# Second feed-forward stage, chunks 2 and 3: routing weights spread over partitions by transfers instead of by a product

**Profile.** The page is one execution under the profiler, slowest core; times in us unless marked ns, Lnnn a source line. Parts: engine busy times, 40 slices in busy tenths (PEclk is TensorE's granted clock), DMA queues, the critical chain, the costliest instruction groups (busy, mean ns, idle before and its releaser), DMA issues.

```text
span 467.0 us, 8510 instructions
## 1 busy us (share of the span) xinstructions
PE 434.7 (93%) x3064; PEld 235.6 (50%) x3064; DVE 367.0 (79%) x770; ACT 314.9 (67%) x628; POOL 175.1 (37%) x189
## 2 busy tenths in 40 slices
PE   1989999999995899999999999999898999999996
PEld 0656666676562423232323232333436777767673
DVE  2958777778869899999999999998537686877753
ACT  5364667675553788888888888888796555464543
POOL 5165555544562503030303131313213454454553
PEclk9999999999996899999999999999999999999999
DMA  8730000321562140302020200000000000000000
GB/s 250 155 72 12 0 3 0 109 72 38 182 232 89 51 134 3 93 2 92 2 93 2 92 2 3 3 2 2 0 2 0 2 0 1 1 25 22 1 22 23
DMA packets 21598, 22.07 MB, mean 47 GB/s; under 512 B 2962, under 2 KB 17170, under 8 KB 21556
## 3 DMA queue, kind: packets, MB, share of 16 engines
q1 hardware_dynamic: 21556, 21.53, 15.4%
HBM read 11.74 MB, written 9.44 MB: 45 GB/s over the span
## 4 chain that ended last, share of the span: by engine, by line
PE 73%; DVE 11%; ACT 6%; issue 4%; POOL 3%; DMA 1%; POOLq 0%; DVEq 0%; ACTq 0%
PE ps L1002 15%; PE ps L988 11%; PE ps L775 7%; PE ps L955 7%; PE ps L777 6%; PE ps L776 6%; PE ps L842 3%; ACT pr L751 3%; PE ps L823 3%; PE ps L836 3%; PE ps L837 3%; PE ps L965 2%; POOL hl L476 2%; PE ps L894 2%; DVE pr L1211 1%
## 5 line engine op out<-in xcount | busy, mean ns | idle before, releaser
L751 ACT ACTIVATE pr<-ps 128x512 f32<-128x512 f32 (+2 forms) x320 | 154.1, 570 | 28.0 <-PE ps L988 26.5
L476 POOL TENSOR_TENSOR hl<-pr,hh 128x512 fp32r<-128x512 f32 x79 | 102.1, 1294 | 95.1 <-ACT hh L576 95.0
L1298 DVE TENSOR_REDUCE m<-ps 128x2 f32<-128x1024 f32 (+1 forms) x96 | 108.2, 1172 | 2.6 <-PE ps L965 0.9
L1201 DVE TENSOR_TENSOR pr<-ps,pr 128x512 f32<-128x512 f32 x80 | 55.1, 689 | 54.2 <-ACT pr L546 43.6
L515 POOL TENSOR_SCALAR_AFFINE_SELECT pr<-pr 128x512 f32<-128x512 f32 x64 | 41.5, 661 | 141.7 <-ACT pr L751 141.7
L546 ACT ACTIVATE pr<-ps 128x512 f32<-128x512 f32 x80 | 47.7, 597 | 66.0 <-PE ps L777 65.3
L988 PE MATMUL ps<-Qs,Ks 50*128 50x512 bf16 (+3 forms) x384 | 83.7, 331 | 2.8 <-ACT pr L751 2.2
L1002 PE MATMUL ps<-pr,Vs 128*9 128x512 f32 (+3 forms) x768 | 80.0, 489 | 0.9 <-POOL pr L515 0.9
L955 PE MATMUL ps<-Ks,Qs 48*128 48x512 bf16 (+3 forms) x384 | 73.5, 339 | 6.5 <-DVE m L1298 4.6
L988 PEld LDWEIGHTS ps<-Qs,Ks 50*128 50x128 bf16 x384 | 25.4, 94 | 77.9 <-ACT pr L751 69.0
L1211 DVE TENSOR_TENSOR pr<-ps,pr 128x512 f32<-128x512 f32 x80 | 54.3, 681 | 1.5 <-PE ps L823 0.7
(11 more groups left out here) (134 smaller groups left out, 632.0 us busy)
## 6 DMA issues: line engine op xcount, KB each, us to landing
rows<-oT SPq DMA_DIRECT2D x48, 128.0 KB
Qs<-rows SPq DMA_DIRECT2D x16, 256.0 KB, 3.6
Ks<-rows SPq DMA_DIRECT2D x16, 256.0 KB, 4.2
rows<-pads SPq DMA_DIRECT2D x2, 1024.0 KB, 11.2
x<-in_x SPq DMA_DIRECT2D x1, 768.0 KB, 10.4
out_dram<-x SPq DMA_DIRECT2D x3, 256.0 KB, 2.3
oT<-in_w_gate SPq DMA_DIRECT2D x1, 640.0 KB, 5.3
oT<-in_w_up SPq DMA_DIRECT2D x1, 640.0 KB, 6.6
```

The lines of the kernel that those rows point to most:

```text
L476: pool.tensor_tensor(hl[:, g % 2, :], hidden(ffn_sems.index(s), g), hh[:, g % 2, :].bitcast(F32), ALU.subtract)\
L751: act.activation(pr[:, U % NPB, h:h + n, 0:w], ps[:, st_bank(i), 0:n * w].rearrange("k (h q) -> k h q", h=n), ACT.Exp)\
L1201: dve.tensor_tensor(su[:, g % 3, :], ps[:, U_BANKS[f % 2], :], sg[:, f % 2, :], ALU.mult).then_inc(s["su_done"], 1)
L1298: dve.reduce_max(old[:, pair:HQ:PAIRS], ps[:, banks[0]:banks[1] + 1, 0:w], AX.X).then_inc(a_done, 1)
```

**Old kernel.**

- time, median of 3 (lowest to highest): 469.38 us (469.17 to 472.07)
- profiled execution, its own time: 468.74 us
- its span: 467.0 us
- TensorE busy: 434.7 us (93% of the span)
- VectorE busy: 367.0 us (79%)
- ScalarE busy: 314.9 us (67%)
- GpSimd busy: 175.1 us (37%)
- TensorE's granted clock, mean: 0.985 of full speed
- chain of work that ended last: TensorE 73%, VectorE 11%, ScalarE 6%, issue 4%, GpSimd 3%

**Computes.**

```python
x = x + 0.5 * ffn(layernorm(x))
x = x + attn(layernorm(x))
x = x + 0.5 * ffn(layernorm(x))

def ffn(xt):
    gates = softmax(xt @ Wg.T)
    scores, inds = top_k(gates, 2)
    scores = scores / sum(scores)
    g = einsum('td,ehd->teh', xt, We_gate)
    u = einsum('td,ehd->teh', xt, We_up)
    y_all = einsum('teh,edh->ted', silu(g) * u, We_down)
    y = sum(take_along_axis(y_all, inds) * scores)
    shared = silu(xt @ Ws_gate.T) * (xt @ Ws_up.T) @ Ws_down.T
    return y + sigmoid(xt @ Wsg.T) * shared
```

**Patch.** In chunks 2 and 3 of the second stage the product with `sel`, the three bf16 parts and their turn are gone. The weights of a chunk are turned in f32 into rows (`turn_c`, four transposes), copied to SBUF (`evac_c`), stored to DRAM by one transfer of 17 rows, and loaded back by nine transfers that repeat each row over the 64 (or, for the shared expert, 128) partitions that need it: in pieces of 1, 1, 2 and 4 tiles, two transfers each, and one for the shared expert. They land in the attention's stacks, which are free by then. `times_u` leaves its product in the PSUM bank of up, and `times_c` multiplies that with the loaded tile. Up gets three banks in turn and gate two, since the bank of `weights` is free. To have the weights in time, the norm, logits and routing of chunks 2 and 3 move some tiles earlier, and chunk 2's out projection with them (its end from tile 9 to tile 7 of chunk 0); chunk 3's starts at tile 8 of chunk 0 and ends in tile 7 of chunk 1. The order of experts in the hidden tiles is changed so that a tile holds expert f and expert f+8.

```diff
+SPREAD_BANKS = (1, 2, 3)
+SPREAD = (2, 3)
+SPREAD_USES = (1,)
+PIECES = ((0, 1), (1, 2), (2, 4), (4, 8))
+OUT_TURNS = {(0, 0): (2, 0, 2), (0, 2): (2, 2, 2), (0, 8): (3, 0, 2), (1, 0): (3, 2, 1), (1, 2): (3, 3, 1)}
+OUT_NORMS = {(0, 1): (2, 0, 2), (0, 3): (2, 2, 2), (0, 9): (3, 0, 2), (1, 1): (3, 2, 1), (1, 3): (3, 3, 1)}
+OUT_BACK = {(0, 4): 2, (1, 4): 3}
+OUT_COPY = {(0, 5): 2, (1, 5): 3}
+OUT_PROJECT = {(0, 6): 2, (1, 6): 3}
+OUT_ADD = {(0, 7): 2, (1, 7): 3}
+STATS_AT = ({2: 5, 3: 1}, {2: 7, 3: 7})
+SHIFT_AT = ({2: 6, 3: 2}, {2: 8, 3: 8})
+NORM_AT = (8, 9)
+COPY_X, LOW_X, LOGITS, COPY_LOGITS, TURN_LOGITS = (0, 1), (0, 1), (1, 2), (2, 3), (2, 3)
+ROUTE, EXPERTS, TANH, WEIGH, TURN_C = (3, 4), (3, 5), (4, 5), (5, 6), (7, 8)
...
+            def spread_weights(use, c):
+
+                sp.wait_ge(ffn_sems[use]["cT_ready"], c + 1)
+                sp.dma_start(cd[use, c, :, :], lgT[:]).then_inc(c_stored[use], 16)
+                sp.wait_ge(c_stored[use], (c - SPREAD[0] + 1) * 16)
+                for i, (lo, hi) in enumerate(PIECES):
+                    for half in range(2):
+                        sp.dma_start(c_tiles(use, c, lo, hi)[half * MH:(half + 1) * MH, :, :].rearrange("p f t -> p (f t)"),
+                                     cd[use, c, half * (NF - 2) + lo:half * (NF - 2) + hi, :].rearrange("f t -> (f t)")
+                                     .unsqueeze(0).broadcast_to([MH, (hi - lo) * CH])).then_inc(c_spread[use][c - SPREAD[0]][i], 16)
+                sp.wait_ge(ffn_sems[use]["h_ready"], SPREAD[0] * NF)
+                sp.dma_start(c_tiles(use, c, NF - 2, NF - 1).rearrange("p f t -> p (f t)"),
+                             cd[use, c, E:E + 1, :].broadcast_to([P, CH])).then_inc(c_spread[use][c - SPREAD[0]][len(PIECES)], 16)
...
+                def evac_c(self, c):
+                    act.wait_ge(self.s["cT_psum"], c + 1)
+                    act.activation(lgT[:], ps[0:NR, FRONT_BANK, :], ACT.Copy).then_inc(self.s["cT_ready"], 1)
...
+                def turn_c(self, c):
+                    pe.wait_ge(self.s["cp_ready"], c + 1)
+                    for t in range(TC):
+                        ins = pe.transpose(ps[0:NR, FRONT_BANK, t * P:(t + 1) * P], cf[:, t, :], ident[:])
+                    ins.then_inc(self.s["cT_psum"], 1)
...
                 def up(self, c, f, between=lambda: None):
                     s, g = self.s, c * NF + f
-                    ge(pe, s["sg_ready"], g)
-                    self.product(ps[:, G_BANK, :], wgh[:, f, :], wgl[:, f, :], c).then_inc(s["g_psum"], 1)
+                    ge(pe, s["sg_ready"], g if g_bank(self.use, g) == g_bank(self.use, g - 1) else g - 1)
+                    self.product(ps[:, g_bank(self.use, g), :], wgh[:, f, :], wgl[:, f, :], c).then_inc(s["g_psum"], 1)
                     between()
-                    ge(pe, s["su_done"], g - 1)
-                    self.product(ps[:, U_BANKS[f % 2], :], wuh[:, f, :], wul[:, f, :], c).then_inc(s["u_psum"], 1)
+                    if spread(self.use, c) and g - SPREAD[0] * NF >= len(U_BANKS):
+                        pe.wait_ge(s["h_ready"], g - 2)
+                    else:
+                        ge(pe, s["su_done"], g - 1)
+                    self.product(ps[:, u_bank(self.use, g), :], wuh[:, f, :], wul[:, f, :], c).then_inc(s["u_psum"], 1)
...
                 def weights(self, g):
 
-                    if g < 0:
+                    if g < 0 or spread(self.use, g // NF):
                         return
...
                 def times_u(self, g):
...
+                    if spread(self.use, g // NF):
+                        u = ps[:, u_bank(self.use, g), :]
+                        dve.tensor_tensor(u, u, sg[:, f % 2, :], ALU.mult).then_inc(s["su_done"], 1)
+                        return
...
                 def times_c(self, g):
...
+                    if spread(self.use, g // NF):
+                        c = g // NF
+                        lo = min(f, NF - 2)
+                        if f < NF - 2:
+                            dve.wait_ge(c_spread[self.use][c - SPREAD[0]][piece_of(f)], 2 * 16)
+                        else:
+                            dve.wait_ge(c_spread[self.use][c - SPREAD[0]][len(PIECES)], 16)
+                        dve.tensor_tensor(hidden(self.use, g), ps[:, u_bank(self.use, g), :], c_tiles(self.use, c, lo, lo + 1)[:, 0, :],
+                                          ALU.mult).then_inc(s["h_ready"], 1)
+                        return
```

More of the change, by code:

```diff
@@ L143, in first_lag, with spread, piece_of, turned_bank @@
     return 1 if use == 0 and c == 0 else 0
+SPREAD = (2, 3)
+SPREAD_USES = (1,)
+PIECES = ((0, 1), (1, 2), (2, 4), (4, 8))
+def spread(use, c):
+    return use in SPREAD_USES and c in SPREAD
+def piece_of(f):
+    return next(i for i, (lo, hi) in enumerate(PIECES) if lo <= f < hi)
+def turned_bank(use, c):
+    return (SIDE_BANK, EXTRA_BANK)[use] if spread(use, c + 1) and not spread(use, c) else FRONT_BANK
+def u_bank(use, g):
+    if spread(use, g // NF):
+        return SPREAD_BANKS[(g - SPREAD[0] * NF) % len(SPREAD_BANKS)]
+    return U_BANKS[g % NF % 2]
+def g_bank(use, g):
+    first = SPREAD[0] * NF + (4 if use == 0 else 0)
+    extra_free = use in SPREAD_USES and g >= first and (use == 1 or g // NF == SPREAD[0])
+    return EXTRA_BANK if extra_free and g % 2 == 0 else G_BANK
+STATS_AT = ({2: 5, 3: 1}, {2: 7, 3: 7})
[3 more added lines that the diff above has]
+ROUTE, EXPERTS, TANH, WEIGH, TURN_C = (3, 4), (3, 5), (4, 5), (5, 6), (7, 8)
+def stats_at(use, c):
+    return STATS_AT[use][c + 2] if spread(use, c + 2) else 9
+def shift_at(use, c):
+    return SHIFT_AT[use][c + 2] if spread(use, c + 2) else -1
 def c_bank(use, g):
@@ L255, in macaron, with c_tiles @@
         TAIL = NCH * NF - 2
+        stacks4 = [v[:, 0:4].rearrange("p s c h t -> p (s c h t)").bitcast(F32).rearrange("p (f t) -> p f t", t=CH) for v in (Qs, Ks)]
+        stacks2 = [v[:, 4:6].rearrange("p s c h t -> p (s c h t)").bitcast(F32).rearrange("p (f t) -> p f t", t=CH) for v in (Qs, Ks)]
+        def c_tiles(use, c, lo, hi):
+            if lo == NF - 2:
+                return hid[:, 2 + c - SPREAD[0], :].unsqueeze(1)
+            if use == 1:
+                return stacks4[c - SPREAD[0]][:, lo:hi, :]
+            if c == SPREAD[0]:
+                return hid[:, 8 + lo:8 + hi, :]
+            return stacks2[lo // 4][:, lo % 4:(hi - 1) % 4 + 1, :]
         def hidden(use, g):
@@ L274, in macaron @@
         rows = nc.dram_tensor("rows", [2, B, CB, NQ, 2, GROUP, PAIRS, CH], BF16, kind="Internal").ap()
+        cd = nc.dram_tensor("cd", [2, NCH, NR, CH], F32, kind="Internal").ap()
         out_v = out.rearrange("(n p) d -> p n d", p=P)
@@ L306, in macaron @@
         ffn_sems = [{n: sem(f"{n}{k}") for n in FFN_SEMS} for k in range(2)]
+        c_stored = [sem(f"c_stored{k}") for k in range(2)]
+        c_spread = [[[sem(f"c_spread{k}{c}{i}") for i in range(len(PIECES) + 1)] for c in SPREAD] for k in range(2)]
         bqs_ready = sem("bqs_ready")
@@ L418, in _ @@
                     load_stack(1, N - 1, range(CB))
+            spread_weights(1, 2)
             for c in range(NCH - 1):
+                if c == NCH - 2:
+                    spread_weights(1, 3)
                 sp.wait_ge(ffn_sems[1]["y_added"], c + 1)
@@ L457, in _ @@
                                compare_op=ALU.not_equal, fill=1.0, base=0,
-                               pattern=[[-P // MH, E * MH // P], [-1, P // MH], [0, MH]], channel_multiplier=1)
+                               pattern=[[-1, E * MH // P], [-E * MH // P, P // MH], [0, MH]], channel_multiplier=1)
             step(pool.affine_select(out=sel[0:NR, E * MH // P:NF, :], in_=sel[0:NR, E * MH // P:NF, :],
@@ L492, in _ @@
                     low_h(s, c * NF + f - 2)
-                    if f == 0 and c + 1 < NCH:
+                    if f == 0 and c + 1 < NCH and not spread(0, c + 1):
                         front(s, c + 1)
+                    if f == shift_at(0, c):
+                        front(s, c + 2)
                     if c == 0 and f == 3:
@@ L521, in _ @@
                 for f in range(NF):
-                    if f == 0 and c + 1 < NCH:
+                    if f == 0 and c + 1 < NCH and not spread(1, c + 1):
                         front(s, c + 1)
+                    if f == shift_at(1, c):
+                        front(s, c + 2)
                     low_h(s, c * NF + f - 2)
@@ L545, in silu @@
                     ge(act, s["su_done"], g - 1)
-                    act.activation(sg[:, f % 2, :], ps[:, G_BANK, :], ACT.Silu).then_inc(s["sg_ready"], 1)
+                    act.activation(sg[:, f % 2, :], ps[:, g_bank(self.use, g), :], ACT.Silu).then_inc(s["sg_ready"], 1)
                 def norm(self, c):
@@ L556, in evac_lgT @@
                     act.wait_ge(self.s["lgT_psum"], c + 1)
+                    if spread(self.use, c - 1):
+                        act.wait_ge(c_stored[self.use], (c - SPREAD[0]) * 16)
```

(94 more changed lines are left out.)

**Predicted.** The prediction took chunks 2 and 3 to be bound by TensorE, busy 14.82 of 15 us at the end of chunk 2. It summed -4.6 - 1 + 1.8 = -3.8 us to 465.6 us, between 462.6 and 469.8.

**Outcome.** The edit hardly moved the run time (+0.49%).

The changed kernel takes 471.63 us (median of 12 runs, 470.63 to 474.74) against 469.77 us for the kernel before (12 runs beside them). The ratio is 1.0049, with a 95% interval of 1.003 to 1.0068: about half a per cent slower, where a gain of 3.8 us was forecast. The profiled execution has a span of 469.0 us.

A forecast was written before the change was run, and what follows sets the result against it.

The forecast's parts named there:

- The products: Chunks 2 and 3: one 0.23 us matmul with the 0/1 matrix leaves each of 20 tiles, saving 4.6 us, all on the path.
- 1 us back at the change of chunks: From chunk 2 to 3 TensorE's chain waits for the copied turned weights; about 0.5 us a chunk returns, 1 us in all.
- The transfers mostly hidden: Copy, store and first load take 4.5 to 6.5 us from tile 8; about three tiles, 6 to 7 us, mostly hide them.
- The late pieces and the fuller VectorE tiles in chunks 0 and 1: Later load pieces, 1 MB the largest, and VectorE tiles crowded by out projection and routing cost 1.8 us together.
- The strongest way to the other side: Nine transfers share the queue; each chunk's start and fourth tile wait some 3 us, 6 us for two chunks, giving 470.8 us.

**Why the prediction was wrong.**

**The main cause.** The change takes 4.6 us of products away and pays more for the rearrangement that makes room for it: moving the out projection, norms and routing earlier, with the weights still spread by the product, gave 476.23 us beside 469.34 us, 6.9 us more. The largest single part shown of that is a hold-up of VectorE by GpSimd at tile 8 of chunk 0, 2.15 us. The statistics of the norm of chunk 2 had moved to just ahead of it, from tile 9 to tile 7. Their end let both engines go at once: VectorE to its two products and the weights of chunk 1, GpSimd to a root and then to two subtractions of 512 columns (the low parts of two tiles' results), of which one had queued behind the root. Two VectorE instructions of 4 and 64 elements then took 1.25 and 1.28 us instead of 0.17 and 0.23 us, everything behind them on VectorE came 2.1 us later, and TensorE stood 2.03 us. With these two subtractions cut to one column the changed kernel took 468.3 us instead of 471.63 us, faster than the kernel before (ratio 0.997, 0.9951 to 0.9989); the same cut in the kernel before gained nothing (470.46 beside 469.77 us). The traces show it at the place (us from the first up product of tile 9 of chunk 0 to that of tile 1 of chunk 1):

| kernel | from | to | us |
|---|---|---|---|
| before | 377.07 | 383.02 | 5.95 |
| changed, the two subtractions cut short | 379.08 | 386.36 | 7.28 |
| changed, GpSimd's ready subtraction first | 379.34 | 387.74 | 8.40 |
| changed | 379.42 | 388.85 | 9.43 |
| the moves alone | 378.93 | 389.69 | 10.76 |

The Trainium skill's page "SBUF — State Buffer" has this in its section "Who interferes with whom": VectorE and GpSimd share a pair of SBUF ports under an exclusive lock, taken by a VectorE instruction with two SBUF inputs (against a GpSimd instruction that reads SBUF) or in a two-port mode, and the one that comes second blocks until the first has finished. The traces agree: the 64-element products and additions that were held have two inputs in SBUF and end within 0.1 us of GpSimd's subtraction, while VectorE's product of a PSUM and an SBUF operand, at 375.13 us, takes its usual 0.68 us beside one, and the search for the experts, whose instructions read a single array each, is not lengthened either (0.17 us). The held instruction of 4 elements has one SBUF input; that it ran in a two-port mode fits the page, but the trace does not name the mode.

Point by point:

- **The products, 20 x 0.23 = 4.6 us, all on the path: right.** A tile with no side work, late in chunk 3, takes 2.10 us instead of 2.32 us, 0.22 us less for each of 20; in the trace chunks 2 and 3 get 4.2 us back in all. The kernel with moves and transfers is 4.6 us faster than the one with the moves alone (471.63 and 476.23 us), but that these two figures meet so closely is partly luck: the two kernels also differ in the clock and in how the weights are turned.
- **1 us back at the change of chunks, for the wait on the turned weights: wrong.** There was little to get back: in the kernel before TensorE is busy 14.82 of the 15 us at the end of chunk 2. And the weights are turned in tile 8 now, where TensorE waits 1.06 us for them in chunk 2. By the trace it is the same hold-up, not tried by a run: a 64-element addition takes 1.31 us there beside a GpSimd subtraction of 1.27 us.
- **The transfers mostly hidden: right.** The copy took 0.57 us, the first load was issued 2.8 us after the store and landed about 3.0 us later, 6.4 us in all where 4.5 to 6.5 us were put. The large pieces took 7.7 and 8.5 us. VectorE waited 1.5 us for loads, TensorE not at all.
- **The late pieces and the fuller VectorE tiles in chunks 0 and 1, charged at 1.8 us together: the step that failed.** The prediction named the right place and gave no working for the size. TensorE waited for no piece; the moves cost 6.9 us. The charge counted work that crowds; what it left out is which instructions of VectorE and GpSimd would meet, and that one holds the other up. The kernel before showed this once: at the end of chunk 2 a VectorE instruction of 68 elements takes 1.21 us instead of 0.23 us beside a GpSimd subtraction.
- **The strongest way to the other side, loads that land late and cost 6 us, 470.8 us in all: it did not happen.** The time did come out on the other side, but not by that way; that 470.8 us lies near the measured 471.63 us is chance.

The run with the moves alone splits the measured 1.9 us into +6.9 us and -4.6 us (the 0.4 us that are left lie between the two medians of the kernel before). Both parts come from that one run, so their sum is no check. The trace is another way: in the changed kernel chunks 0 and 1 lose 5.3 us and chunks 2 and 3 give 4.2 us back. Of the 5.3 us the hold-up in tile 8 is 2.15 us. The rest, some 3 us, was not taken apart by runs: 1.3 us are lost in the same stretch with the subtractions cut short (7.28 against 5.95 us), 1.5 us in chunk 0 ahead of it. The order of VectorE's blocks may be part of that: with the search for the experts moved into the emptier tile 6 the kernel took 470.26 us, 1.4 us less, and that difference is not clear of the noise. The 6.9 us of the moves alone hold two things more: a wait of 1.4 us for turned weights, behind an addition held for 1.33 us in chunk 2, as in the changed kernel; and 1.3 us at half clock, since up to the end of the 2.03 us wait its trace runs like that of the changed kernel (6.49 and 6.50 us from the first mark of the table) and only behind it takes 1.34 us longer.

**What to carry to other kernels.**

Before moving side work to another place, look at what its end releases on both VectorE and GpSimd: VectorE instructions with two SBUF inputs, and some with one, that meet a long GpSimd instruction cost that instruction's time, however small they are (1.25 us instead of 0.17 us for 4 elements here); those with an operand in PSUM were not held. On an in-order queue, put what is ready ahead of what waits for another engine: with GpSimd's ready subtraction ahead of the root that waited for the statistics the kernel took 469.85 instead of 471.63 us. Look for such meetings in the trace of the kernel before, too: one stood there. And run the rearrangement without the gain that it is made for; here that one kernel showed -4.6 and +6.9 us apart.

**What the runs showed of the hardware.**

The size of the hold-up: an instruction of 4 elements a partition on VectorE was held for all of a 1.28 us GpSimd subtraction that had begun 0.06 us before it.

Behind a wait of 2 us TensorE's granted clock can fall. In the run with the moves alone TensorE waits 2.0 us up to 385.4 us, and soon after it is at work again the clock goes to half, 1.2 of 2.4 GHz, until about 390 us (windows: busy us and count by engine, granted clock, transfers):

```profile
385.00:386.00 1.00, 0.58 (x3) 0.51 (x4) 0.97 (x4) 0.60 (x1) 0.00 (x0) 1.00 0.00 0
386.00:388.00 2.00, 2.00 (x12) 1.86 (x11) 1.50 (x4) 0.63 (x2) 1.28 (x1) 0.67 0.00 0
388.00:390.00 2.00, 2.00 (x8) 1.07 (x8) 0.00 (x0) 0.76 (x2) 0.00 (x0) 0.50 0.03 8
390.00:392.00 2.00, 2.00 (x9) 1.49 (x9) 1.07 (x2) 0.91 (x2) 1.02 (x1) 0.97 0.00 0
```

In the profiled execution of the changed kernel the clock stays at 1.00 behind the same wait, and the same work up to tile 1 of chunk 1 takes 1.34 us less. In the run with VectorE's blocks spread evenly the clock falls again behind a wait of 2.03 us (0.72 on average from 386 to 392 us). Four of the changed kernel's 12 runs, with a mean clock of 0.972, took 474.3 to 474.7 us, the others (0.979 to 0.989) 470.6 to 472.5 us; with GpSimd's two subtractions cut to one column no run was below 0.983, and all ten lie within 467.6 to 468.8 us. So a part of the 3.3 us between the medians is probably the clock. That it fell because of the wait was not tried by itself, and runs of the kernel before, which has no such wait, show a lower mean clock at times as well (0.978, 471.55 to 471.97 us).
